# Mamba layer and expert feed-forward on one core: SiLU from ScalarE's own table, D skip as a diagonal matmul, projections moved

## Chip, cores and metric

One of the cores of a Trainium2 chip runs the whole program; no other core takes part. The metric is the device time of one execution in microseconds. The engines are TensorE (PE in the profile, its weight loads PEld), VectorE (DVE), ScalarE (ACT), GpSimd (POOL) and SyncE (SP, which here only issues transfers).

## The reference, cut to what matters

The input is 2 sequences of 2048 rows of 128 floats. A Mamba layer with residuals runs first; a layer of 8 experts (each row goes through one of them) follows and is not touched by the change.

```
xz = layer_norm(x) @ in_proj_w                 # 128 -> 512
u, z = xz[..., :256], xz[..., 256:]
u = silu(depthwise_causal_conv(u, conv_w, conv_b))      # 4 taps
dt, Bm, Cm = split(u @ x_proj_w)               # 8, 16, 16 columns
delta = softplus(dt @ dt_proj_w + dt_proj_b)   # 256 channels
A = -exp(A_log)
h_t = exp(delta_t * A) * h_(t-1) + delta_t * Bm_t * u_t     # 256 channels x 16 states
y_t = sum over states of (h_t * Cm_t)  +  u_t * D
y = y * silu(z)
out = y @ out_proj_w
```

## The kernel before

The 4096 rows are 8 chunks (f = 0 to 7) of 512 columns; everything is float32, channels on the partitions. The 256 channels are 2 halves of 128. For the scan, the 256 x 16 channel-state pairs of a chunk are 32 tiles of 128 x 512 (k = 0 to 31): one tile holds 32 channels times 4 states; 4 tiles (J = 4) are a group `gr`, and a chunk has 8 groups. A tile k passes through

- ScalarE: `exp_tile` (L623), da = exp(delta_rep * a_rep), into a ring of 8 tiles. Tile k may only be written when scan k - 8 is done, so ScalarE is at most 8 tiles ahead of the scan.
- VectorE: `mul` (L443), dbu = w_ps * bc_rep, then `scan` (L455), the recurrence itself, into a ring `h` of 16 tiles. They are issued in pairs: two muls, two scans.
- GpSimd: h * C in place (L351), four tiles of a group behind one copy of the carries (L342).
- TensorE: `spread_w` (L760) puts w = delta * u of the next group into one of two banks `w_ps`; `sum_states` (L773, L779) sums the states of 8 tiles (a pair of groups) into the bank `y_ps` of the half. Tile scans at k = 0, 8, 16, 24 wait until `sum_states` has read the ring slots that they overwrite.

Each engine runs its own program in order. The body of chunk f also does, at fixed k or gr, the work for chunks f + 1 and f + 2: `normalise`, `norm_out`, `project_u` and `project_z` of chunk f + 2; `project_bc_dt`, `project_delta`, softplus of chunk f + 1 (ScalarE: Abs, Relu, then Exp, Identity, Ln; VectorE: `log1p_error`, L419; GpSimd: two operations, L332 and L334; VectorE: `delta_u`, L424, which makes w). Chunks 0 to 5 have this whole work ("first"), chunks 1 to 5 as a hardware loop; chunk 6 prepares only chunk 7, and so has no SiLU; chunk 7 prepares nothing.

SiLU before: ScalarE writes half of the pre-activation and its tanh (L557, L558 for u; L565 for z), and VectorE finishes it as (tanh + 1) * x: `silu_u` (L404, one operation of 128 x 1024) at k = 24 and `silu_z` (L412, two of 128 x 512) at k = 28. `gate` (L431) multiplies y by 0.5 and by the gate. ScalarE's table of functions is changed with ACT_TABLE_LOAD: to the logarithm (before L593) and back (before L558 or L623).

D skip before: ScalarE makes du = D * u (`skip`, L608, two per chunk), and every one of the four `sum_states` of a chunk adds du with two matmuls of 32 columns of the identity (L773) ahead of the sums over h (L779).

The two banks `pa` serve transposes, u, z, B/C/dt, delta and the output projection one after the other, by semaphores.

Before chunk 0 comes a prologue that prepares chunks 0 and 1 and, on VectorE, copies `a_rep` (L480).

Of the kernel before, what the change touches and what calls it, by code (L numbers as in the profile page):

```python
# [13 lines left out]
def mamba_layer(nc, x, in_proj_w, conv_w, conv_b, x_proj_w, dt_proj_w, dt_proj_b, A_log, D, out_proj_w,  # L14
# [11 lines left out]
    C = 512  # L26
# [15 lines left out]
    with ExitStack() as ctx:  # L42
# [12 lines left out]
        conv_b_half = sb("conv_b_half", [P, HALVES])  # L55
# [6 lines left out]
        d_skip = sb("d_skip", [P, HALVES])  # L62
        w_out = sb("w_out", [P, HALVES, DM])
# [36 lines left out]
        du = sb("du", [P, HALVES, C])  # L100
# [39 lines left out]
        halfbias_ready = sem("halfbias_ready")  # L140
# [30 lines left out]
        du_ready = sem("du_ready")  # L171
# [183 lines left out]
        def _(dve):  # L355
# [37 lines left out]
            v.tensor_scalar(conv_b_half[:, :], conv_b_half[:, :], 0.5, None, ALU.mult).then_inc(halfbias_ready, 1)  # L393
# [3 lines left out]

            def chunk_copy(buf, n):
                return buf[:, at(n % UZ, 1), :, :].rearrange("p o h t -> p (o h t)")

            def silu_u(n):

                dve.wait_ge(uact_done, 2 * n + 2)
                v.scalar_tensor_tensor(out=chunk_copy(u, n), in0=chunk_copy(zg, n), scalar=1.0, in1=chunk_copy(u, n),  # L404
                                       op0=ALU.add, op1=ALU.mult).then_inc(u_ready, 1)

            def silu_z(n, banks=pa):

                for half in range(HALVES):
                    z = zg[:, at(n % UZ, 1), half, :].rearrange("p o t -> p (o t)")  # L410
                    dve.wait_ge(zact_done, 2 * n + half + 1)
                    v.scalar_tensor_tensor(out=z, in0=z, scalar=1.0, in1=banks[half][:, :],  # L412
                                           op0=ALU.add, op1=ALU.mult).then_inc(zg_done, 1)
# [8 lines left out]
            def delta_u(n):  # L422
                dve.wait_ge(delta_ready, n + 1)
                v.tensor_tensor(w[:, at(n % 2, 1), :, :].rearrange("p o h t -> p (o h) t"), delta[:, :, :],  # L424
                                u[:, at(n % UZ, 1), :, :].rearrange("p o h t -> p (o h) t"), ALU.mult).then_inc(w_ready, 1)

            def gate(f, half):
                dve.wait_ge(nsum_done, 4 * f + 2 * half + 2)
                if half == 0 and (not isinstance(f, int) or f >= 1):
                    dve.wait_ge(op_done, f)  # L430
                v.scalar_tensor_tensor(out=yg[:, half, :], in0=y_ps[half][:, :], scalar=0.5,  # L431
                                       in1=zg[:, at(f % UZ, 1), half, :].rearrange("p o t -> p (o t)"),
                                       op0=ALU.mult, op1=ALU.mult).then_inc(yg_done, 1)
# [24 lines left out]
            silu_u(0)  # L458
# [16 lines left out]
            silu_z(0, y_ps)  # L475
# [39 lines left out]
        def _(act):  # L515
# [4 lines left out]
            for dst, src in ((conv_b_half, conv_b), (dt_bias, dt_proj_b), (d_skip, D)):  # L520
# [29 lines left out]
            def tanh_u(n, half):  # L550
                pre = u[:, at(n % UZ, 1), half, :].rearrange("p o t -> p (o t)")
                th = zg[:, at(n % UZ, 1), half, :].rearrange("p o t -> p (o t)")
                act.wait_ge(consts_ready, 1)
# [3 lines left out]
                a.activation(pre, pa[1 - half][:, :], ACT.Identity, scale=0.5, bias=conv_b_half[:, half:half + 1])  # L557
                a.activation(th, pa[1 - half][:, :], ACT.Tanh, scale=0.5,  # L558
                             bias=conv_b_half[:, half:half + 1]).then_inc(uact_done, 1)

            def tanh_z(n, half, banks=pa):
                act.wait_ge(consts_ready, 1)
                act.wait_ge(zmm_done, 2 * n + half + 1)
                act.wait_ge(u_ready, n + 1)
                a.activation(zg[:, at(n % UZ, 1), half, :].rearrange("p o t -> p (o t)"), banks[half][:, :],  # L565
                             ACT.Tanh, scale=0.5).then_inc(zact_done, 1)
# [17 lines left out]
            def softplus_logs(n):  # L584
# [7 lines left out]
                a.activation(delta[:, :, :], e[:, :, :], ACT.Identity, bias=1.0).then_inc(one_plus_ready, 1)  # L592
                a.activation(ln[:, :, :], e[:, :, :], ACT.Ln, bias=1.0).then_inc(ln_ready, 1)  # L593
# [35 lines left out]
            act.wait_ge(halfbias_ready, 1)  # L629
            tanh_u(0, 0)  # L630
            tanh_u(0, 1)
# [835 lines left out]
```

## Time and profile before

| | |
|---|---|
| median of 3 runs (lowest to highest) | 732.43 us (732.2 to 733.0) |
| span of the profiled execution | 726.2 us |
| median less that span (start and end around it) | 6.2 us |
| VectorE busy | 618.8 us, 85% of the span |
| TensorE, GpSimd, ScalarE busy | 495.9, 493.1, 384.5 us |
| prologue, up to the first mul of chunk 0 | 0 to 57.2 us |
| chunks 0 to 7, first mul to last scan | 57.2 to 560.0 us |
| last gate, output projection, expert layer | 560.0 to 726.2 us |

The profile has no time of its own for the profiled execution, only its span; the times are of other executions of the same program. A share of busy time over the whole span mixes three stages: the chunks, where VectorE works without pause, the prologue, and the expert layer.

### The profile page before, as it was taken

Reading aid. Unit: us, or ns where it says so; the run is one execution under the profiler, and the core shown is the slowest. Engines: PE = TensorE matmul, PEld = TensorE weight load, DVE = VectorE, ACT = ScalarE, POOL = GpSimd, SP = SyncE. Lnnn points to the kernel's source line nnn. Section 1 sums busy time; section 2 is a strip of 40 time slices with the busy share of each in tenths; the row PEclk is TensorE's granted clock in tenths of the full one; section 3 lists DMA queues with packets and bytes.
Section 4 is the critical chain, followed back from the end, with each engine's and each line's share of the span. In section 5 each row is a group of like instructions: output and inputs, shape, how many; then the busy total and the mean of one; then the engine's idle time right before and its main releaser. Section 6 shows DMA issues by size and latency. Waiting matters only on the chain. (4 is left out here: it accounts for less than half of the span.)

```text
span 726.2 us, 9367 instructions
## 1 busy us (share of the span) xinstructions
PE 495.9 (68%) x2095; PEld 238.9 (33%) x2095; DVE 618.8 (85%) x1015; ACT 384.5 (53%) x674; POOL 493.1 (68%) x460
## 2 busy tenths in 40 slices
PE   0775758785784777588667857657885633888874
PEld 0332212231231223122222311222352222888864
DVE  3369999999999999999999999999999474555553
ACT  1369845664684567468556736754543100555542
POOL 5503795788679668867966886796767363477774
PEclk9997988998998899798989989796899755899997
DMA  6084422604312250442225047322602088878760
GB/s 171 4 155 107 90 64 56 117 9 103 88 35 58 61 116 5 102 87 42 54 65 116 1 104 187 59 53 64 232 0 100 22 299 222 307 261 297 287 226 19
DMA packets 45964, 80.69 MB, mean 111 GB/s; under 512 B 9005, under 2 KB 18545, under 8 KB 45680
## 3 DMA queue, kind: packets, MB, share of 16 engines
q1 hardware_dynamic: 41408, 74.67, 38.6%
q0 software_dynamic: 2496, 4.76, 2.5%
q10 hardware_dynamic: 2032, 0.95, 0.6%
q8 instruction: 9, 0.15, 0.1%
q14 instruction: 19, 0.16, 0.1%
HBM read 31.46 MB, written 9.45 MB: 56 GB/s over the span
## 5 line engine op out<-in xcount | busy, mean ns | idle before, releaser
L351 POOL TENSOR_TENSOR h<-h,bc_rep 128x512 f32<-128x512 f32 x256 | 330.8, 1323 | 10.7 <-POOL carry L342 2.9
L455 DVE TENSOR_TENSOR_SCAN h<-da,carry,dbu 128x512 f32<-128x512 f32 x256 | 312.2, 1259 | 0.6 <-PE y_ps L779 0.6
L623 ACT ACTIVATE da<-delta_rep,a_rep 128x512 f32<-128x512 f32 x256 | 177.9, 718 | 140.1 <-DVE h L455 139.9
L760 PE MATMUL w_ps<-w,spread 128*128 (+1 forms) x128 | 85.6, 756 | 123.6 <-DVE dbu L443 123.5
L443 DVE TENSOR_TENSOR dbu<-w_ps,bc_rep 128x512 f32<-128x512 f32 x256 | 162.8, 680 | 0.0
L779 PE MATMUL y_ps<-h,gather 128*32 128x512 f32 x512 | 124.5, 631 | 0.0
L342 POOL COPY carry<-h 128x4 f32 (+1 forms) x64 | 18.0, 281 | 137.2 <-DVE h L455 137.2
L760 PEld LDWEIGHTS w_ps<-w,spread 128*128 128x128 f32 x128 | 22.1, 215 | 165.4 <-issue 88.5
L779 PEld LDWEIGHTS y_ps<-h,gather 128*32 128x32 f32 x512 | 32.4, 121 | 98.6 <-issue 98.6
L724 PE MATMUL pa<-xn_t,w_tap 128*128 (+1 forms) x128 | 61.7, 629 | 1.0 <-ACT xn_t L547 1.0
L1129 POOL DMA_INDIRECT out<-done_rows,id_out x39 | 39.6, 1015 | 20.9 <-DVE done_rows L1277 11.4
L1118 POOL DMA_INDIRECT rows<-x_rows,id_in x39 | 38.1, 977 | 21.6 <-issue 10.4
L773 PE MATMUL y_ps<-du,ident 128*32 128x512 f32 x128 | 46.9, 822 | 8.0 <-POOL h L351 8.0
L1395 PE MATMUL f_bank<-xhat_t,now 128*128 128x128 f32 x312 | 46.8, 298 | 1.3 <-ACT xhat_t L1312 1.3
L1406 PE MATMUL f_bank<-now,hidden_t 128*128 128x128 f32 x312 | 44.6, 290 | 0.0
L1256 DVE TENSOR_SCALAR xhat<-rows 128x128 f32<-128x128 f32 x39 | 14.3, 367 | 34.0 <-DMA rows<-x_rows,id_in 33.8
L1312 ACT ACTIVATE xhat_t<-f_bank,now 128x128 f32<-128x128 f32 x39 | 17.8, 457 | 46.8 <-PE f_bank L1384 46.2
L1395 PEld LDWEIGHTS f_bank<-xhat_t,now 128*128 128x128 f32 x312 | 41.9, 209 | 2.0 <-issue 1.9
L1406 PEld LDWEIGHTS f_bank<-now,hidden_t 128*128 128x128 f32 x312 | 41.2, 205 | 0.0
L724 PEld LDWEIGHTS pa<-xn_t,w_tap 128*128 128x128 f32 x128 | 25.8, 203 | 34.4 <-issue 33.0
L1328 ACT ACTIVATE hidden_t<-f_bank,now 128x128 f32<-128x128 f32 x78 | 24.4, 363 | 23.8 <-PE f_bank L1395 23.4
L1265 DVE TENSOR_SCALAR hidden_t<-f_bank,now 128x128 f32<-128x128 f32 x78 | 23.7, 346 | 9.2 <-PE f_bank L1395 8.9
(190 smaller groups left out, 615.4 us busy)
## 6 DMA issues: line engine op xcount, KB each, us to landing
now<-record SPq DMA_DIRECT2D x39, 579.0 KB, 4.0
bc_rep<-bc_scratch SPq DMA_DIRECT2D x32, 512.0 KB, 10.4
delta_rep<-delta SPq DMA_DIRECT2D x256, 64.0 KB, 2.0
record<-w_turned SPq DMA_DIRECT2D x2, 2048.0 KB, 11.2
x_rows<-x_ext SPq DMA_DIRECT2D x4, 532.0 KB, 8.6
x_ext<-in_L_attn_x SPq DMA_DIRECT2D x4, 512.0 KB, 9.8
xn_t<-in_L_ffn_W SPq DMA_DIRECT2D x1, 2048.0 KB, 9.5
w_turned<-xn_t SPq DMA_DIRECT2D x1, 2048.0 KB, 14.1
```

The costliest lines, as they stand in the source:

```text
L351: g.tensor_tensor(hk, hk, c_rep, ALU.mult).then_inc(hc_done, 1)
L443: v.tensor_tensor(dbu[k % 2][:, :], w_ps[gr % 2][:, :], bc_rep[:, at(f % 2, 1), j, :].rearrange("p o t -> p (o t)"), ALU.mult).then_inc(mu ...
L455: v.tensor_tensor_scan(h[:, k % H_RING, :], da[:, k % DA_RING, :], dbu[k % 2][:, :], carry[:, at(slot(f), 1), k], ALU.mult, ALU.add).then_ ...
L623: a.activation(da[:, k % DA_RING, :], delta_rep[:, gr, :], ACT.Exp, scale=a_rep[:, gr, j:j + 1]).then_inc(exp_done, 1)
L724: last = t.matmul(pa[1 - half][:, :], w_tap[:, k, P * half:P * half + P], xn_t[:, xn_cols(n, k)], start=(k == 0), stop=(k == TAPS - 1))
L760: t.matmul(w_ps[gr % 2][:, :], spread[:, q, :], w[:, at(f % 2, 1), half, :].rearrange("p o t -> p (o t)"), start=True, stop=True).then_inc ...
L773: t.matmul(y_ps[half][DG * q:DG * q + DG, :], ident[:, DG * q:DG * q + DG], du[:, half, :], start=True, stop=False)
L779: last = t.matmul(y_ps[half][DG * q:DG * q + DG, :], gather[:, :], h[:, k % H_RING, :], start=False, stop=(j == J - 1))
L1118: g.indirect_dma_start(out=rows[:, u, :], out_offset=None, in_=x_rows, in_offset=IndexOn(id_in[:, i:i + 1], 0)).then_inc(rows_in[u], 16)
L1129: g.indirect_dma_start(out=out, out_offset=IndexOn(id_out[:, i:i + 1], 0), in_=done_rows[:, i % RING, :], in_offset=None, bounds_check=T - ...
L1395: last = t.matmul(bk[2 + 2 * half + u % 2][:, P * c:P * c + P], now[:, u, W1_AT + f0:W1_AT + f0 + P], xhat_t[:, u % 2, :], start=True, sto ...
L1406: last = t.matmul(bk[6 + u % 2][:, 0:D], hidden_t[:, u % 2, P * c:P * c + P], now[:, u, W2_AT + D * c:W2_AT + D * c + D], start=(c == 0), ...
```

## The change

- u: one Silu activation per half (with the bias) in place of Identity, Tanh and VectorE's operation; z: one Silu per half in place of Tanh and VectorE's operation. `u_ready` now counts halves and is signalled by ScalarE.
- All of it happens in one visit of ScalarE at k = 18: softplus's logarithm (moved from k = 16 to k = 18), load of the Silu table, u half 0, u half 1, z half 0, z half 1, load of the Exp table. Loads are written out by hand: three per chunk instead of two in chunks 0 to 5.
- `project_u` goes from gr 2 and 4 to gr 1 and 2, `project_z` from gr 6 to gr 3, behind `sum_states(f, 0)`.
- D skip: two diagonal matrices `diag_d` are made once; `sum_states` of an even pair begins the bank with one matmul of 128 columns from u; the odd pairs add nothing, and `skip` is gone.
- `base_out` goes from k = 20 to k = 12, `x1_out` from k = 26 to k = 28.

Its core, cut:

```
 dve:
-            silu_u(0)
...
             delta_u(0)
-            silu_z(0, y_ps)
             dve.wait_ge(arep_mm, 1)
...
             last.then_inc(arep_ready, 1)
-            silu_u(1)
-            silu_z(1)
+            dve.wait_ge(arep_ready, 1)
...
-                    if first and k == 24:
-                        silu_u(f + 2)
                     if k == 26:
                         gate(f, 0)
-                    if first and k == 28:
-                        silu_z(f + 2)
 act:
+            def silu_u(n, half):
                 act.wait_ge(umm_done, 2 * n + half + 1)
                 if not isinstance(n, int) or n >= UZ:
                     act.wait_ge(yg_done, 2 * (n - UZ) + half + 1)
+                a.activation(u[:, at(n % UZ, 1), half, :].rearrange("p o t -> p (o t)"), pa[half][:, :],
+                             ACT.Silu, bias=conv_b_col[:, half:half + 1]).then_inc(u_ready, 1)
+
+            def silu_z(n, half, banks=pa):
                 act.wait_ge(zmm_done, 2 * n + half + 1)
...
+                             ACT.Silu).then_inc(zg_done, 1)
...
                 a.activation(delta[:, :, :], e[:, :, :], ACT.Identity, bias=1.0).then_inc(one_plus_ready, 1)
+                a.preload_act_table_set("natural_log")
                 a.activation(ln[:, :, :], e[:, :, :], ACT.Ln, bias=1.0).then_inc(ln_ready, 1)
...
-                    if k == 7:
-                        skip(f, 0)
-                    if k == 19:
-                        skip(f, 1)
...
-                    if second and k == 16:
+                    if second and k == 18:
                         softplus_logs(f + 1)
...
+                    if first and k == 18:
+                        to_silu()
+                        silu_u(f + 2, 0)
+                        silu_u(f + 2, 1)
+                        silu_z(f + 2, 0)
+                        silu_z(f + 2, 1)
+                    if second and k == 18:
+                        to_exp()
 pe:
             def project_u(n, half):
                 pe.wait_ge(xn_ready, n + 1)
                 if not isinstance(n, int) or n >= 1:
-                    pe.wait_ge(dact_done, 2 * n + half - 1)
+                    pe.wait_ge(dact_done, 2 * n)
...
             def project_z(n, banks=pa):
-                pe.wait_ge(uact_done, 2 * n + 2)
                 for half in range(HALVES):
-                    if half == 1 and (not isinstance(n, int) or n >= 3):
-                        pe.wait_ge(x1_done, n - 2)
+                    if banks is pa:
+                        pe.wait_ge(u_ready, 2 * n + half + 1)
...
             def sum_states(f, pair):
                 half = pair // 2
-                pe.wait_ge(hc_done, K * f + 8 * pair + 8)
                 if pair % 2 == 0:
...
-                for q in (2 * (pair % 2), 2 * (pair % 2) + 1):
-                    t.matmul(y_ps[half][DG * q:DG * q + DG, :], ident[:, DG * q:DG * q + DG], du[:, half, :],
+                    t.matmul(y_ps[half][:, :], diag_d[:, half, :], u[:, at(f % UZ, 1), half, :].rearrange("p o t -> p (o t)"),
                              start=True, stop=False)
+                pe.wait_ge(hc_done, K * f + 8 * pair + 8)
```

On ScalarE, the middle of chunk 0 (da are the exponentials of the scan, e, delta and ln the softplus of chunk 1, u and zg the SiLU of chunk 2). Before:

```order
L623 ACTIVATE da<-delta_rep,a_rep 128x512 x8
L586 ACTIVATE e<-ln 128x1024
L592 ACTIVATE delta<-e 128x1024
L593 ACT_TABLE_LOAD
L593 ACTIVATE ln<-e 128x1024
L557 ACTIVATE u<-pa1,conv_b_half 128x512
L558 ACT_TABLE_LOAD
L558 ACTIVATE zg<-pa1,conv_b_half 128x512
L623 ACTIVATE da<-delta_rep,a_rep 128x512 x3
L608 ACTIVATE du<-u,d_skip 128x512
```

The same place after the change:

```order
L594 ACTIVATE da<-delta_rep,a_rep 128x512 x10
L563 ACTIVATE e<-ln 128x1024
L569 ACTIVATE delta<-e 128x1024
L570 ACT_TABLE_LOAD
L571 ACTIVATE ln<-e 128x1024
L526 ACT_TABLE_LOAD
L535 ACTIVATE u<-pa0,conv_b_col 128x512
L535 ACTIVATE u<-pa1,conv_b_col 128x512
L542 ACTIVATE zg<-pa0 128x512
L542 ACTIVATE zg<-pa1 128x512
L529 ACT_TABLE_LOAD
L594 ACTIVATE da<-delta_rep,a_rep 128x512 x13
```

Four activations and a third load stand together between two exponentials; the pieces that stood at k = 19, 24 and 30 are gone.

On TensorE, groups 0 to 5 of chunk 0 (w_tap is the projection of u, win that of z, both for chunk 2; spread is `spread_w`, gather the sum over states). Before:

```order
L760 MATMUL w_ps1<-w,spread 128x512
L724 MATMUL pa1<-xn_t,w_tap 128x512 x4
L760 MATMUL w_ps0<-w,spread 128x512
L773 MATMUL y_ps0<-du,ident 32x512 x2
L779 MATMUL y_ps0<-h,gather 32x512 x8
L760 MATMUL w_ps1<-w,spread 128x512
L724 MATMUL pa0<-xn_t,w_tap 128x512 x4
L760 MATMUL w_ps0<-w,spread 128x512
L773 MATMUL y_ps0<-du,ident 32x512 x2
L779 MATMUL y_ps0<-h,gather 32x512 x8
```

After:

```order
L698 MATMUL pa0<-xn_t,w_tap 128x512 x4
L735 MATMUL w_ps1<-w,spread 128x512
L698 MATMUL pa1<-xn_t,w_tap 128x512 x4
L735 MATMUL w_ps0<-w,spread 128x512
L746 MATMUL y_ps0<-u,diag_d 128x512
L753 MATMUL y_ps0<-h,gather 32x512 x8
L706 MATMUL pa0<-xn_t,win 128x512
L706 MATMUL pa1<-xn_t,win 128x512
L735 MATMUL w_ps1<-w,spread 128x512
L735 MATMUL w_ps0<-w,spread 128x512
```

Both projections of u are early, z follows the first sum, and the second sum has lost its D matmuls.

On VectorE, the end of the prologue (delta and w belong to chunk 0, `a_rep` to all chunks, the last row is the first mul of chunk 0). Before:

```order
L419 SCALAR_TENSOR_TENSOR delta<-delta,ln 128x1024
L471 TENSOR_TENSOR delta<-e,delta 128x1024
L473 TENSOR_TENSOR delta<-delta,relu 128x1024
L424 TENSOR_TENSOR w<-delta,u 128x1024
L412 SCALAR_TENSOR_TENSOR zg<-zg,y_ps 128x512 x2
L480 COPY a_rep<-dbu 32x4 x32
L404 SCALAR_TENSOR_TENSOR u<-zg,u 128x1024
L412 SCALAR_TENSOR_TENSOR zg<-zg,pa 128x512 x2
L443 TENSOR_TENSOR dbu<-w_ps,bc_rep 128x512 x2
```

After:

```order
L398 SCALAR_TENSOR_TENSOR delta<-delta,ln 128x1024
L451 TENSOR_TENSOR delta<-e,delta 128x1024
L453 TENSOR_TENSOR delta<-delta,relu 128x1024
L404 TENSOR_TENSOR w<-delta,u 128x1024
L459 COPY a_rep<-dbu 32x4 x32
L424 TENSOR_TENSOR dbu<-w_ps,bc_rep 128x512 x2
```

Five operations on gates and u no longer stand between w and the first mul.

## Rows read from the trace of the kernel before

**Rows 1.** The page: span, and busy time of each engine.
```profile
span 726.2 us, 9367 instructions
PE 495.9 (68%) x2095; PEld 238.9 (33%) x2095; DVE 618.8 (85%) x1015; ACT 384.5 (53%) x674; POOL 493.1 (68%) x460
```

**Rows 2.** Busy time by stretch: chunk 6, then chunk 2, first mul to first mul.
```profile
439.84:501.46 61.62, 41.03 (x158) 14.55 (x157) 61.62 (x70) 36.50 (x55) 47.67 (x42) 0.83 0.42 97
184.36:248.23 63.87, 45.77 (x153) 15.85 (x152) 63.87 (x72) 39.08 (x60) 48.63 (x42) 0.89 0.30 67
```

**Rows 3.** All waits of DVE from 57 to 560 us: total, times, longest.
```profile
DVE h L455 <- PE y_ps L779: 0.6, 1, 0.6
```

**Rows 4.** Timeline of DVE in chunk 2: start, duration, engine, line, operation.
```profile
203.87 2.44 DVE L455 TENSOR_TENSOR_SCAN h<-da,carry,dbu 128x512 f32<-128x512 f32 x2
...
219.83 2.44 DVE L455 TENSOR_TENSOR_SCAN h<-da,carry,dbu 128x512 f32<-128x512 f32 x2
...
229.26 1.63 DVE L404 SCALAR_TENSOR_TENSOR u<-zg,u  x1
230.81 1.28 DVE L443 TENSOR_TENSOR dbu<-w_ps,bc_rep 128x512 f32<-128x512 f32 x2
...
234.37 1.51 DVE L424 TENSOR_TENSOR w<-delta,u 128x1024 f32 x1
...
239.96 1.25 DVE L412 SCALAR_TENSOR_TENSOR zg<-zg,pa 128x512 f32 x2
241.13 1.28 DVE L443 TENSOR_TENSOR dbu<-w_ps,bc_rep 128x512 f32<-128x512 f32 x2
```

**Rows 5.** Timeline of POOL in chunk 2, then POOL and DVE in chunk 6.
```profile
224.87 4.94 POOL L351 TENSOR_TENSOR h<-h,bc_rep 128x512 f32<-128x512 f32 x4 [0.15 <-POOL carry L342]
229.76 1.18 POOL L342 COPY carry<-h 128x4 f32 x1
...
485.50 5.92 POOL L351 TENSOR_TENSOR h<-h,bc_rep 128x512 f32<-128x512 f32 x4
...
488.21 2.09 DVE L424 TENSOR_TENSOR w<-delta,u 128x1024 f32<-128x1024 f32 x1
```

**Rows 6.** Timeline of ACT in chunk 2, then a group of ACT by form.
```profile
201.67 1.04 ACT L586 ACTIVATE e<-ln 128x1024 f32<-128x1024 f32 x1
...
204.20 1.28 ACT L593 ACT_TABLE_LOAD   x1
205.50 1.06 ACT L593 ACTIVATE ln<-e 128x1024 f32<-128x1024 f32 x1
...
L558 ACT ACTIVATE zg<-pa,conv_b_half 128x512 f32 x10 | 6.8, 682 | 0.1
```

**Rows 7.** Timeline of PE in chunk 2: sums of pairs 0 and 2.
```profile
207.05 4.23 PE L779 MATMUL y_ps<-h,gather 128*32 128x512 f32 x16
...
241.58 4.04 PE L779 MATMUL y_ps<-h,gather 128*32 128x512 f32 x16
```

**Rows 8.** Timeline of the prologue, ACT's last u and DVE.
```profile
28.97 0.69 ACT L557 ACTIVATE u<-pa,conv_b_half 128x512 f32<-128x512 f32 x1 [2.15 <-PE pa L724]
...
30.26 1.23 DVE L404 SCALAR_TENSOR_TENSOR u<-zg,u 128x1024 f32<-128x1024 f32 x1 [7.16 <-ACT zg L558]
...
46.23 1.23 DVE L424 TENSOR_TENSOR w<-delta,u 128x1024 f32<-128x1024 f32 x1
...
48.57 5.46 DVE L480 COPY a_rep<-dbu 32x4 f32<-32x4 f32 x32
...
57.23 1.29 DVE L443 TENSOR_TENSOR dbu<-w_ps,bc_rep 128x512 f32<-128x512 f32 x2
```

**Rows 9.** The first bc_rep transfers, issued 35.8 to 37.2 us.
```profile
DMA to landing us min/median/max: 5.6/10.7/14.0
```

**Rows 10.** Timeline of PE behind the last scan: sum of pair 3.
```profile
565.48 1.92 PE L773 MATMUL y_ps<-du,ident 128*32 128x512 f32 x4 [8.00 <-POOL h L351]
...
567.18 5.07 PE L779 MATMUL y_ps<-h,gather 128*32 128x512 f32 x16
```

More of the change, by code:

```diff
@@ L62, in mamba_layer @@
         d_skip = sb("d_skip", [P, HALVES])
+        diag_d = sb("diag_d", [P, HALVES, P])
         w_out = sb("w_out", [P, HALVES, DM])
@@ L396, in _ @@
             variances(1, EARLY, BLOCKS)
[L398 to L413, printed above, removed]
             def log1p_error(n):
@@ L548, in norm_out, with to_silu, to_exp @@
                              bias=b_col[:, :]).then_inc(xn_ready, 1)
[L550 to L553, printed above, removed]
+            def to_silu():
+                a.preload_act_table_set("silu_and_others")
+            def to_exp():
+                a.preload_act_table_set("exp_and_others")
+            def silu_u(n, half):
                 act.wait_ge(umm_done, 2 * n + half + 1)
@@ L556, in tanh_u @@
                     act.wait_ge(yg_done, 2 * (n - UZ) + half + 1)
[L557 to L562, printed above, removed]
+                a.activation(u[:, at(n % UZ, 1), half, :].rearrange("p o t -> p (o t)"), pa[half][:, :],
+                             ACT.Silu, bias=conv_b_col[:, half:half + 1]).then_inc(u_ready, 1)
+            def silu_z(n, half, banks=pa):
                 act.wait_ge(zmm_done, 2 * n + half + 1)
-                act.wait_ge(u_ready, n + 1)
+                if not isinstance(n, int) or n >= UZ:
+                    act.wait_ge(yg_done, 2 * (n - UZ) + half + 1)
                 a.activation(zg[:, at(n % UZ, 1), half, :].rearrange("p o t -> p (o t)"), banks[half][:, :],
-                             ACT.Tanh, scale=0.5).then_inc(zact_done, 1)
+                             ACT.Silu).then_inc(zg_done, 1)
             def bc_out(n):
@@ L628, in _ @@
             normalise(1)
-            act.wait_ge(halfbias_ready, 1)
-            tanh_u(0, 0)
-            tanh_u(0, 1)
+            to_silu()
+            silu_u(0, 0)
+            silu_u(0, 1)
+            to_exp()
             bc_out(0)
@@ L635, in _ @@
             softplus_logs(0)
-            tanh_z(0, 0, y_ps)
-            tanh_z(0, 1, y_ps)
-            tanh_u(1, 0)
-            tanh_u(1, 1)
+            to_silu()
+            silu_z(0, 0, y_ps)
+            silu_z(0, 1, y_ps)
+            silu_u(1, 0)
+            silu_u(1, 1)
+            for half in range(HALVES):
+                last = a.activation(diag_d[:, half, :], ident[:, :], ACT.Identity, scale=d_skip[:, half:half + 1])
+            last.then_inc(diag_ready, 1)
             act.wait_ge(small_mm, 1)
             a.activation(small_t[:, :, :].rearrange("p i e -> p (i e)"), y_ps[0][:, 0:3 * E], ACT.Identity).then_inc(small_ready, 1)
-            tanh_z(1, 0)
-            tanh_z(1, 1)
+            silu_z(1, 0)
+            silu_z(1, 1)
+            to_exp()
             act.wait_ge(arep_ready, 1)
@@ L721, in project_u @@
                 if not isinstance(n, int) or n >= 1:
-                    pe.wait_ge(dact_done, 2 * n + half - 1)
+                    pe.wait_ge(dact_done, 2 * n)
                 for k in range(TAPS):
-                    last = t.matmul(pa[1 - half][:, :], w_tap[:, k, P * half:P * half + P], xn_t[:, xn_cols(n, k)],
+                    last = t.matmul(pa[half][:, :], w_tap[:, k, P * half:P * half + P], xn_t[:, xn_cols(n, k)],
                                     start=(k == 0), stop=(k == TAPS - 1))
@@ L860, in body @@
                         sum_states(f - 1, 3)
-                    if first and gr == 2:
-                        project_u(f + 2, 0)
-                    if first and gr == 4:
-                        project_u(f + 2, 1)
+                    if first and gr in (1, 2):
+                        project_u(f + 2, gr - 1)
+                    if gr >= 3 and gr % 2:
+                        sum_states(f, (gr - 3) // 2)
+                    if first and gr == 3:
+                        project_z(f + 2)
                     if finish and gr == 4:
                         if first:
-                            pe.wait_ge(uact_done, 2 * f + 5)
+                            pe.wait_ge(zg_done, 2 * f + 6)
                         elif second:
@@ L873, in body @@
                         project_out(f - 1)
-                    if gr >= 3 and gr % 2:
-                        sum_states(f, (gr - 3) // 2)
-                    if first and gr == 6:
-                        project_z(f + 2)
                     if not first:
```

47 lines of the change are left out of this document (18 added, 29 removed).

## The prediction

> **What bounds the kernel now.** I read the page's busy times first: VectorE is busy 618.8 of 726.2 us, TensorE and GpSimd near 495, ScalarE 384.5 [rows 1]. That is an average over stages, so the next view is the list of VectorE's waits between 57 and 560 us: one wait of 0.6 us in 503 us [rows 3]. The busy times by stretch say the same of single chunks: VectorE is busy for 63.87 of the 63.87 us of chunk 2 and 61.62 of the 61.62 us of chunk 6, TensorE at most 46, GpSimd 49, ScalarE 39 [rows 2]. So in the chunks the time is the sum of VectorE's operations, and a microsecond taken from it is won once per chunk, as long as no other engine comes too late. The timeline of the prologue shows a second path: SiLU of chunk 0, softplus, w, the copies of `a_rep`, SiLU of chunk 1, first mul at 57.23 [rows 8]. The third place is behind the last scan, where TensorE adds the last states while all wait [rows 10].
>
> **VectorE in chunks 0 to 5.** `silu_u` (L404) holds the engine from 229.26 to the next mul at 230.81, 1.55 us; the two of `silu_z` from 239.96 to 241.13, 1.17 us [rows 4]. Together 2.72 us per chunk that leave VectorE. `gate` stays one operation of the same operands and size. If that were all, six chunks would give 16.3 us.
>
> But chunk 6 already runs without any SiLU, and there w (L424) takes 2.09 us, not 1.51 as in chunk 2 [rows 4, 5]. The timeline of GpSimd explains it. Its four products of a group take 4.94 us, 1.235 each. In chunk 6 w starts 2.71 us behind the start of GpSimd's group: two products are over, the third has 1.00 us to go. If w must let that one end and then takes 1.09 us of its own, it lasts 2.09. The same sum holds for L404 in chunk 2: it starts 4.39 us behind GpSimd's start at 224.87, so the fourth product has 0.55 left; 0.55 + 1.09 = 1.64, and the row says 1.63 [rows 4, 5].
> The Trainium skill (SBUF — State Buffer, Who interferes with whom) has the rule for it: an operation of VectorE with two inputs in SBUF and a GpSimd operation that reads SBUF share a port pair that is locked for the whole instruction, so the second waits until the first is through. By that rule the trace agrees with these two rows.
> After the change w of chunk 2 starts 1.55 us earlier, at 232.82. GpSimd's group before it ends at 229.81 as now, and the carry copy no longer waits behind L404 (that one shows 1.18 us), so the next group starts some 0.3 us later, at 230.1: w starts 2.7 us into it, just as in chunk 6. I take 2.09 us: 0.58 us of the 2.72 go back. Left are 2.14; chunk 6 against chunk 2 as a whole is 2.25 shorter [rows 2]. I take 2.2, the middle; six chunks give **13.2 us**. Bounds: 2.14 and 2.72 per chunk, and up to 3.1 if w caught no product at all (1.09 us).
>
> **ScalarE's visit at k = 18**, the work that must hide. The costs: from the start of e to the start of ln 3.83 us, ln 1.06, so 4.9 for the logarithm part [rows 6]. A table load is 1.28 us, and ln starts 1.30 behind the start of its load [rows 6]. Silu does not occur in the trace; its nearest row is Tanh with a bias column from the same banks, 0.68 us [rows 6]. Bounds: nothing, which changes nothing since VectorE sets the time, and twice that, as if it were evaluated in two passes; I take 0.68. z cannot start before TensorE has projected it into the bank that u has just left, some 0.6 us; two u, this gap, two z: 3.3 us. The visit: 4.9 + 1.3 + 3.3 + 1.3 = 10.8 us.
> The cover: exponential 18 may start when scan 10 is done, 1.2 into the pair at 203.87, so at 205.1; it ends at 205.7, the visit at 216.5, exponential 19 at 217.2. VectorE wants it for scan 19, the second of the pair at 219.83, at 221.0. **3.8 us are to spare**, and Silu at twice the cost (2.7 more) still fits. With that cover gone, each microsecond beyond it costs six. What queues behind the visit is every exponential from 19 on; ScalarE then makes one in 0.6 us against VectorE's 1.8 per tile and catches up in a few tiles. VectorE needs ln for L419 at k = 18, some 6 us behind its end, so moving the logarithm two tiles costs nothing.
> The Trainium skill (ScalarE: Activation LUTs, What ACT_TABLE_LOAD costs) speaks against this change: it gives each switch 1.28 us and a drain of 1.38 more. With three switches the visit would be 4.1 us longer than by the row and miss scan 19 by some 0.3 us per chunk. The row with ln at 1.30 behind the load shows no such drain, so my sum has none.
>
> **TensorE.** Its wait for the h products moves behind the D matmul; the sum of pair 0 in chunk 2 ends at 211.3 [rows 7], with the diagonal matmul in place of four narrow ones I leave that as it is (from nothing to the 1.92 us that the narrow ones take in [rows 10]). z is wanted when u half 0 is done, at 205.7 + 4.9 + 1.3 + 0.7 = 212.6: it is just free. `project_out` then waits for z's activations, to about 215; it has until the spread of the next group, several microseconds. The tightest later is the sum of pair 2, which ends at 245.6 [rows 7] against scan 0 of chunk 3 at 248.23 + 1.2: 3.8 us to spare, of which 1.2 go, because `silu_z` lay behind the point where that sum starts. 2.6 remain. The odd pairs lose their D matmuls; so the one wait of VectorE, 0.6 us in chunk 7, should go: **0.6 us**.
>
> **Prologue.** u of chunk 0 is ready at 30.26 + 1.23 = 31.49 now. With one Silu in place of L557 it would be at 28.97 + 0.69 = 29.66: 1.83 us, on the path to w [rows 8]. The load back to Exp lies beside the B/C projection. Between the end of w (47.46) and the copies lie 1.11 us of `silu_z(0)`, between the end of the copies (54.03) and the first mul 3.20 us of SiLU for chunk 1 and its wait [rows 8]. Sum **6.1 us**; first mul at 51.1. Two things could come late. The last bc_rep transfer lands at latest at 37.2 + 14.0 = 51.2 [rows 9], 1.83 earlier after the change, so 49.4, 1.7 us before the mul. ScalarE has behind its ln two loads, six activations of 0.68 and two short ones for `diag_d`, about 7.6 us, while VectorE has four operations of 1.23 and 5.46 of copies, 10.4 us; ScalarE's waits for TensorE must fit into 2.8.
>
> **Behind the last scan.** The sum of pair 3 starts at 565.48 with D's matmuls, and the products start at 567.18 [rows 10]. 1.7 us go, but TensorE has sat idle for 8.0 us before, and the matmuls in front are the slow ones of the row pair; the products will then be the slow ones. I take **1.0**, bounds 0.7 and 1.7. The expert layer is the same.
>
> **Sum.** 13.2 + 6.1 + 0.6 + 1.0 = 20.9 us. The profiled span of 726.2 becomes 705.3; the median of the runs is 6.2 above the span, which I keep: 732.4 - 20.9 = **711.5 us**.
>
> **Rivals.**
> - All is hidden, as summed: 711.5, own range 710.0 to 713.0. Chance 0.70.
> - w misses GpSimd's products. It starts only 0.24 us into the third; a shift by more than that the other way lets it go first. Six times 0.58 to 1.0: 705.5 to 708. For it: the margin is small. Against: all shifts come from the same operations, and chunk 6 is exactly this order. 0.10.
> - The visit of ScalarE outlasts its cover: a pause at each table load, or z late behind the sum of pair 0. With 1.4 us more per load each chunk waits 0.3 us and the prologue loses 1 to 2: 714 to 716; a z late by another microsecond adds 6. Against it stands the 1.30 row. 0.10. The Trainium skill's drain (same section) is this case.
> - The prologue gives back 1 to 5 us, by ScalarE's or bc_rep's lateness: 712.5 to 716.5. 0.07.
> - Slower than before: the same visit, but so long that scan 19 waits in each of six chunks more than all gains. The point of decision is 20.9 / 6 = 3.5 us of wait, so a visit 7.3 us longer than 10.8, for instance Silu at 2.5 us in place of 0.68. Above 734. No row is near that. 0.03.
>
> **How the numbers follow.** About 0.2% (1.5 us) is what runs can tell from no change. The first four cases are all faster: 0.97; the last gives slower 0.02 and, at its edge, same 0.01. The range leaves out the far end of the second case and the tails of the third and fifth: 707.5 to 715.0.
>
> **What would show it.** VectorE without idle time from about 51 to 539 us; chunk 2 of 61.6 to 61.8 us; w at 2.1 us in chunks 0 to 6; three loads, four Silu of 0.6 to 0.7 us in one visit under 11 us, and the next exponential at least 3 us before its scan; first mul near 51.1. I am wrong if scan 19 shows a wait for ScalarE, if scan 0 waits for `sum_states`, or if w is at 1.1 to 1.5 us.

## The result and the profile after

The changed kernel takes 705.74 us (median of 4 runs, 704.62 to 706.85) against 732.32 us (4 runs, 731.14 to 733.0) of the kernel before beside it: ratio 0.9647, 95% interval 0.9628 to 0.9666, so faster by 26.6 us. Forecast were 711.5 us and a range of 707.5 to 715.0. The sign was right, the gain was 5.8 us larger than said, and the time lies 1.8 us below the range.

The page of the kernel after, to hold against [rows 1]:

```profile
span 702.9 us, 9101 instructions
PE 483.1 (69%) x1999; PEld 237.5 (34%) x1999; DVE 599.1 (85%) x990; ACT 379.7 (54%) x653; POOL 486.9 (69%) x460
```

VectorE lost 19.7 us of work and is still 85% busy. All waits of VectorE from 45 to 545 us are one, the same as in [rows 3]:

```profile
DVE h L436 <- PE y_ps L753: 0.6, 1, 0.6
```

Chunk 2 by the busy times by stretch (us; then PE, PEld, DVE, ACT, POOL busy; granted clock), beside the second of [rows 2]:

```profile
172.57:234.25 61.68, 44.74 (x142) 16.00 (x141) 61.68 (x69) 38.30 (x57) 47.66 (x42) 0.86 0.32 69
```

61.68 us, all of them VectorE's; 61.6 to 61.8 had been named. It is now as long as chunk 6. The reason why not all of the 2.72 us per chunk came is in the two timelines of chunk 2, VectorE's w and GpSimd's products beside it, to be held against [rows 4, 5]:

```profile
221.01 2.09 DVE L404 TENSOR_TENSOR w<-delta,u 128x1024 f32 x1
```

```profile
218.31 5.92 POOL L348 TENSOR_TENSOR h<-h,bc_rep 128x512 f32<-128x512 f32 x4
```

w starts 2.70 us behind GpSimd (2.7 was said) and takes 2.09 us. GpSimd waits in its turn: this group takes 5.92 us where one without w takes 4.94.

ScalarE's visit in chunk 2, by its timeline:

```profile
194.01 1.04 ACT L563 ACTIVATE e<-ln 128x1024 f32<-128x1024 f32 x1
...
196.55 1.28 ACT L570 ACT_TABLE_LOAD   x1
197.84 1.06 ACT L571 ACTIVATE ln<-e 128x1024 f32<-128x1024 f32 x1
198.92 1.28 ACT L526 ACT_TABLE_LOAD   x1
200.21 1.27 ACT L535 ACTIVATE u<-pa,conv_b_col 128x512 f32 x2
202.19 0.60 ACT L542 ACTIVATE zg<-pa 128x512 f32 x1 [0.71 <-PE pa L706]
203.05 0.60 ACT L542 ACTIVATE zg<-pa 128x512 f32 x1 [0.26 <-PE pa L706]
203.67 1.28 ACT L529 ACT_TABLE_LOAD   x1
204.96 5.09 ACT L594 ACTIVATE da<-delta_rep,a_rep 128x512 f32<-128x512 f32 x8
```

From the start of e to the first exponential behind it the visit lasts 10.95 us (10.8 said). Silu costs 0.6 to 0.7 us, what Tanh cost. Exponential 19 ends near 205.7; scan 19, the second of the pair that starts at 208.03, is due at 209.2. So 3.5 us are to spare, not the 3.8 of the prediction.

The prologue by the timeline, ScalarE and VectorE apart, the answer to [rows 8]:

```profile
15.05 0.23 ACT L506 ACTIVATE a_neg<-a_log 128x32 f32<-128x32 f32 x1 [5.16 <-DMA w_dt<-in_L_attn_dt_proj_w]
27.68 0.69 ACT L535 ACTIVATE u<-pa,conv_b_col 128x512 f32<-128x512 f32 x1 [2.75 <-PE pa L698]
```

```profile
43.11 1.22 DVE L404 TENSOR_TENSOR w<-delta,u 128x1024 f32<-128x1024 f32 x1
44.25 5.46 DVE L459 COPY a_rep<-dbu 32x4 f32<-32x4 f32 x32
49.74 1.30 DVE L424 TENSOR_TENSOR dbu<-w_ps,bc_rep 128x512 f32<-128x512 f32 x2
```

And the place behind the last scan, TensorE's timeline against [rows 10]:

```profile
544.96 4.99 PE L753 MATMUL y_ps<-h,gather 128*32 128x512 f32 x16 [8.00 <-POOL h L348]
```

**Span against span.** By stages, from the profiled executions (the first mul; VectorE's first operation behind the last scan at 559.95 before and 539.42 after; the expert layer's first `f_stats` at 577.30 and 554.99):

| stage | before | after | gain | forecast |
|---|---|---|---|---|
| prologue | 57.23 | 49.74 | 7.5 | 6.1 |
| chunks | 502.72 | 489.68 | 13.0 | 13.2 + 0.6 |
| behind the last scan | 17.35 | 15.57 | 1.8 | 1.0 |
| expert layer | 148.9 | 147.9 | 1.0 | 0 |
| span | 726.2 | 702.9 | 23.3 | 20.9 |

The spans say 23.3 us, the medians 26.6. Each column is one execution, and stages differ from one execution to the next by some 3 us, as the experiments show. The gap between 23.3 and 26.6 is what the first experiment is about.

### The profile page after: what moved, and what is told of

Same layout as the page of the kernel before. It is cut to its first block and busy times, and to the rows that moved or that the text cites. A ratio compares the mean times of both kernels' runs of the same rounds, so it can differ in the third digit from the quotient of the medians.

```text
span 702.9 us, 9101 instructions
## 1 busy us (share of the span) xinstructions
PE 483.1 (69%) x1999; PEld 237.5 (34%) x1999; DVE 599.1 (85%) x990; ACT 379.7 (54%) x653; POOL 486.9 (69%) x460
## 5 line engine op out<-in xcount | busy, mean ns | idle before, releaser
L594 ACT ACTIVATE da<-delta_rep,a_rep 128x512 f32<-128x512 f32 x256 | 175.2, 717 | 132.9 <-DVE h L436 132.2
L339 POOL COPY carry<-h 128x4 f32 (+1 forms) x64 | 12.0, 188 | 127.3 <-DVE h L436 127.3
L753 PEld LDWEIGHTS y_ps<-h,gather 128*32 128x32 f32 x512 | 28.6, 118 | 110.8 <-issue 95.7
L698 PE MATMUL pa<-xn_t,w_tap 128*128 (+1 forms) x128 | 59.5, 611 | 1.6 <-ACT xn_t L522 1.0
L1366 PE MATMUL f_bank<-xhat_t,now 128*128 128x128 f32 x312 | 44.4, 287 | 1.3 <-ACT xhat_t L1283 1.3
L1283 ACT ACTIVATE xhat_t<-f_bank,now 128x128 f32<-128x128 f32 x39 | 17.9, 458 | 49.1 <-PE f_bank L1355 48.4
L1377 PE MATMUL f_bank<-now,hidden_t 128*128 128x128 f32 x312 | 41.9, 278 | 0.0
L1366 PEld LDWEIGHTS f_bank<-xhat_t,now 128*128 128x128 f32 x312 | 39.5, 198 | 2.0 <-issue 1.9
L1377 PEld LDWEIGHTS f_bank<-now,hidden_t 128*128 128x128 f32 x312 | 38.3, 193 | 0.1
L698 PEld LDWEIGHTS pa<-xn_t,w_tap 128*128 128x128 f32 x128 | 24.2, 194 | 34.7 <-issue 33.4
L1355 PE MATMUL f_bank<-f_ident,xhat 128*128 128x128 f32 x39 | 12.4, 319 | 25.4 <-DVE xhat L1227 25.2
```

The costliest lines, as they stand in the source:

```text
L594: a.activation(da[:, k % DA_RING, :], delta_rep[:, gr, :], ACT.Exp, scale=a_rep[:, gr, j:j + 1]).then_inc(exp_done, 1)
L698: last = t.matmul(pa[half][:, :], w_tap[:, k, P * half:P * half + P], xn_t[:, xn_cols(n, k)], start=(k == 0), stop=(k == TAPS - 1))
L753: last = t.matmul(y_ps[half][DG * q:DG * q + DG, :], gather[:, :], h[:, k % H_RING, :], start=False, stop=(j == J - 1))
L1366: last = t.matmul(bk[2 + 2 * half + u % 2][:, P * c:P * c + P], now[:, u, W1_AT + f0:W1_AT + f0 + P], xhat_t[:, u % 2, :], start=True, sto ...
L1377: last = t.matmul(bk[6 + u % 2][:, 0:D], hidden_t[:, u % 2, P * c:P * c + P], now[:, u, W2_AT + D * c:W2_AT + D * c + D], start=(c == 0), ...
```

## The experiments

Each was timed beside the kernel before on the same chip (medians 731.67, 732.13 and 733.28 us in the three groups of runs). Where two kernels of different groups are compared, the difference of their medians is given; since the kernel before moved by up to 1.6 us between groups, such a difference is uncertain by about as much. The letters that stand in some expectations are theories: P, the profiled execution of before was a quick one; L, w waits for the product that GpSimd has under way; W, a later w makes the sum over states late; D, each table load brings a drain of its own; K, the B/C projection of the prologue runs at the lower clock because TensorE stood idle ahead of it.

**The kernel before, once more**, without an edit.

> The kernel before, unchanged. The profiled execution that the sum stood on had a span of 726.2 us, while the timed ones took 731 to 733; all four executions of the changed kernel took 1.75 us more than their span. Theory P (that one execution was a quick one): the time is span + 1.7 to 1.8 here too, the spans lie between 729 and 731, and a profile of one of these shows the same 61.6 and 63.9 us per chunk but a longer prologue or expert layer. Theory Q (the surroundings of the span cost this kernel 6.2 us and the changed one 1.75): spans of 726 with times of 732.

Measured: 731.75 us (12 runs, 729.83 to 734.44), ratio 1.0003 (0.9988 to 1.0019). Here each execution has a span beside its time, and they differ by 1.7 to 1.9 us; so it is in the kernel after (702.9 to 704.62). The profiled execution of before, with its span of 726.2, must then have taken about 728.0 us, an estimate: less than any run of before (the lowest of all was 729.18). The page, VectorE's longest wait in the chunks, and its timeline in the prologue:

```profile
span 731.0 us, 9367 instructions
```

```profile
DVE h L455 <- PE y_ps L779: 2.6, 1, 2.6
```

```profile
48.62 1.22 DVE L424 TENSOR_TENSOR w<-delta,u 128x1024 f32<-128x1024 f32 x1
...
59.62 1.29 DVE L443 TENSOR_TENSOR dbu<-w_ps,bc_rep 128x512 f32<-128x512 f32 x2
```

The wait in chunk 7 is 2.6 us, not 0.6, and the first mul is 2.4 us later than in [rows 8]. The two stages in which the profiled execution was quick are two that the change works on.

Why the wait differs can be read from TensorE in chunk 7, where it also makes small matmuls for the scores of the expert layer (`small_t`). One row of them and the busy times of the stretch that they fill, first in the profile that the prediction used, then in `before_again`:

```profile
521.51 0.61 PE L823 MATMUL pa<-small_t,w 128*128 128x8 f32 x4 [0.47 <-ACT w L651]
518.80:522.30 3.50, 2.54 (x20) 2.02 (x20) 3.50 (x6) 2.91 (x6) 2.33 (x2) 1.00 0.55 234
```

```profile
525.08 1.02 PE L823 MATMUL pa<-small_t,w 128*128 128x8 f32 x4 [0.47 <-ACT w L651]
521.20:526.40 5.20, 4.25 (x19) 3.43 (x18) 5.20 (x8) 2.50 (x5) 2.67 (x4) 0.50 0.40 167
```

The granted clock is 1.00 in the one and 0.50 in the other, and the sum over states that VectorE waits for starts 485.3 and 487.5 us behind the first mul. This stretch ran at 0.50 in four of the five profiles with narrow D matmuls (waits of 2.6, 2.6, 2.6 and 3.3 us; 0.6 in the fifth, the one of the prediction). Of the seven with the diagonal only the kernel after had it (wait 0.6 us); the others did not wait there. Whether the diagonal makes the slow stretch rarer, or what starts it, no run here shows.

**Gate ahead of w, in both kernels.** The exchange moves w by one operation against GpSimd's products.

```
+                    if k == 26:
+                        gate(f, 0)
                     if second and k == 26:
                         delta_u(f + 1)
-                    if k == 26:
-                        gate(f, 0)
```

(in the kernel before the condition of the gate is the same). The kernel before:

> The kernel before, with gate(f, 0) ahead of delta_u(f + 1) at k = 26: w starts 0.6 us later against GpSimd's products. Theory L (w waits for the product in flight, then takes 1.09 us): in chunks 0 to 5 it starts 3.87 us into the group, 0.17 into the fourth product, so it takes 2.15 instead of 1.51, and in chunk 6 it starts 0.84 into the third, so 1.49 instead of 2.09: 6 x 0.64 - 0.60 = 3.2 us slower. Theory F (w's length is fixed by the chunk, not by when it starts): same time, w unchanged.

Measured: 734.57 us, ratio 1.0035 (1.0016 to 1.0054), 2.9 us more than its neighbour (3.2 said). VectorE's timeline of chunk 2:

```profile
173.91 0.66 DVE L431 SCALAR_TENSOR_TENSOR yg<-y_ps,zg 128x512 f32<-128x512 f32 x1
174.49 2.15 DVE L424 TENSOR_TENSOR w<-delta,u 128x1024 f32 x1
```

w of 1.51 us [rows 4] became 2.15 in chunks 0 to 5, and in chunk 6 it went from 2.09 to 1.54, with no other edit. The kernel after:

> The changed kernel with the same exchange. Theory L: w takes 1.49 instead of 2.09 us in chunks 0 to 6, 7 x 0.6 = 4.2 us faster than the changed kernel, about 701.5. Theory F: no difference.

Measured: 703.16 us (702.87 to 704.43), ratio 0.962 (0.9604 to 0.9636), 2.6 us below the changed kernel in the medians, 2.0 by the ratios (about 701.5 said). All five runs are below all four of the changed kernel. GpSimd, then VectorE, in chunk 2:

```profile
217.20 5.93 POOL L348 TENSOR_TENSOR h<-h,bc_rep 128x512 f32<-128x512 f32 x4
```

```profile
219.87 0.65 DVE L412 TENSOR_TENSOR yg<-y_ps,zg 128x512 f32<-128x512 f32 x1
220.45 1.55 DVE L404 TENSOR_TENSOR w<-delta,u 128x1024 f32 x1
```

w starts 3.25 us behind GpSimd's start. Three products of 1.235 end at 3.71, so 0.46 is left, and 0.46 + 1.09 = 1.55, as the row says. The stage of the chunks shrank by 4.7 us: 7 x 0.54 = 3.8 by w, and the wait of 0.6 us is gone too, since TensorE's clock did not fall in chunk 7. Behind the last scan this profile has 16.2 us instead of 15.6, and the expert layer 150.5 instead of 147.9. The code of the expert layer is the same in all twelve profiles, and they have 147.4 to 150.5 us for it: such a difference between two profiles says nothing of the edit.

w alone takes 1.19 to 1.23 us (in the prologue, and in the next experiment); the 1.09 of the sum is what remains of it once a product has held it up. The same sum holds for another operation of VectorE with two inputs in SBUF, `log1p_error` (L398). In chunk 2 of the changed kernel, VectorE and then GpSimd:

```profile
205.06 1.85 DVE L398 SCALAR_TENSOR_TENSOR delta<-delta,ln 128x1024 f32<-128x1024 f32 x1
```

```profile
202.10 5.94 POOL L348 TENSOR_TENSOR h<-h,bc_rep 128x512 f32<-128x512 f32 x4
```

It starts 2.96 us into the group, 0.75 of the third product is left, and 0.75 + 1.09 = 1.84. In the prologue it takes 1.23 us. So up to 0.6 us per chunk may still lie there, an estimate from these rows; no run tried it.

**w two tiles later**, at k = 28 in place of 26 (the kernel after, one number).

> The changed kernel with delta_u at k = 28 instead of 26, where GpSimd has just run out of products. Theory L: w takes 1.2 us, 0.87 less in seven chunks, 6.1 us faster, about 699.6. Rival W: TensorE's spread and sum of pair 2 now start 2.7 us later and end after scan 0 of the next chunk is due (they have some 4 us to spare at the fast TensorE clock, 2 at the slow one), so a wait for y_ps stands at k = 0 and part is given back.

Measured: 703.81 us, ratio 0.9618 (0.9601 to 0.9634), 1.9 us below the changed kernel; 6.1 had been said, so theory L failed on the time and rival W came true. w by its line, and the wait:

```profile
L404 DVE TENSOR_TENSOR w<-delta,u x8: 1189/1191/1225, 44.2 to 471.3; 128x1024 f32 x5, 128x1024 f32<-128x1024 f32 x3
```

```profile
DVE h L436 <- PE y_ps L753: 3.9, 7, 0.6
```

w is free of GpSimd (1.19 us, as in the prologue), 0.9 us less in each of seven chunks, 6.3 in all. But the next group's spread is later, and TensorE's sum before the next chunk with it: seven waits of scan 0, 3.9 us, take most of it back. That leaves 2.4 us, near the 1.9 of the medians.

**Only the D skip.** First the changed kernel with the D skip of before (du by `skip`, two narrow matmuls in each pair, TensorE's wait for the products ahead of them):

```
+                pe.wait_ge(hc_done, K * f + 8 * pair + 8)
                 if pair % 2 == 0:
...
-                    t.matmul(y_ps[half][:, :], diag_d[:, half, :], u[:, at(f % UZ, 1), half, :].rearrange("p o t -> p (o t)"),
+                for q in (2 * (pair % 2), 2 * (pair % 2) + 1):
+                    t.matmul(y_ps[half][DG * q:DG * q + DG, :], ident[:, DG * q:DG * q + DG], du[:, half, :],
                              start=True, stop=False)
-                pe.wait_ge(hc_done, K * f + 8 * pair + 8)
```

> The changed kernel with the D skip as before (du by ScalarE, four narrow matmuls per pair). Theory: D's part is worth only what lies behind the last scan, 1.7 to 1.8 us, since TensorE has room in the chunks; about 707.5 against 705.7. Rival: the narrow matmuls delay z in ScalarE's visit or scan 0, then a wait shows in every chunk and the loss is 4 us or more.

Measured: 709.72 us, ratio 0.9694 (0.967 to 0.9718), 4.0 us above the changed kernel (1.8 expected; the rival named 4 us, but with a wait in every chunk, and there is one wait). Then the reverse, the kernel before with the new D skip alone:

> The kernel before with nothing but the diagonal D matmul. Theory: 1.7 us faster (behind the last scan), the chunks unchanged at 63.9. Rival: nothing measurable, or the 0.6 us wait in chunk 7 goes as well (2.3).

Measured: 728.29 us, ratio 0.9947 (0.9917 to 0.9976), 3.8 us less (1.7 expected, 2.3 by the rival). The D skip was forecast at 1.6 us (0.6 for the wait of chunk 7, 1.0 behind the last scan). VectorE's wait in the first of them, with the narrow matmuls:

```profile
DVE h L436 <- PE y_ps L762: 2.6, 1, 2.6
```

With them in, this wait is 2.6 us; with the diagonal it is 0.6 in the changed kernel. In both profiles the stretch in chunk 7 runs at the clock of 0.50, so 2.0 us is what the diagonal is worth there at that clock. In `b_dskip` the clock did not fall and there is no wait, 2.6 us less than in `before_again`. Behind the last scan `b_dskip` has this sum, against 5.20 us in `before_again` with 1.7 us of narrow matmuls ahead of it:

```profile
567.71 5.64 PE L770 MATMUL y_ps<-h,gather 128*32 128x512 f32 x16 [9.16 <-POOL h L351]
```

The stage there is 1.3 us shorter than in `before_again` (16.2 and 17.5); the changed kernel is 1.8 us shorter than `a_narrow_d` (15.6 and 17.4). So 2.6 + 1.3 = 3.9 and 2.0 + 1.8 = 3.8 us stand beside 3.8 and 4.0 of the medians.

**More table loads in the visit**, in the changed kernel: to Exp and back once (two loads), and four times (eight loads), behind the first `to_silu()`.

```
                         to_silu()
+                        to_exp()
+                        to_silu()
                         silu_u(f + 2, 0)
```

> The changed kernel with two more table loads in ScalarE's visit (to Exp and back to Silu), in chunks 0 to 5. Theory C (a load costs 1.28 us and no more, and 3.8 us are to spare): the visit is 2.6 us longer, no wait on VectorE, same time. Rival D (a load has a drain of 1.4 us that the trace hides elsewhere): visit 5.3 us longer, 1.5 us of wait per chunk, 9 us slower.

Measured: 710.04 us, ratio 0.9704 (0.9678 to 0.973), 4.3 us more. I had said no change, so this failed. VectorE's waits for ScalarE, and then ScalarE and the scan that waits, chunk 2:

```profile
DVE h L436 <- ACT da L594: 4.3, 6, 0.9
```

```profile
200.99 1.28 ACT L526 ACT_TABLE_LOAD   x1
202.28 1.28 ACT L529 ACT_TABLE_LOAD   x1
203.57 1.28 ACT L526 ACT_TABLE_LOAD   x1
...
207.79 0.60 ACT L542 ACTIVATE zg<-pa 128x512 f32 x1 [1.66 <-PE pa L708]
209.20 0.60 ACT L542 ACTIVATE zg<-pa 128x512 f32 x1 [0.81 <-PE pa L708]
```

```profile
211.97 1.28 DVE L436 TENSOR_TENSOR_SCAN h<-da,carry,dbu 128x512 f32<-128x512 f32 x1 [0.62 <-ACT da L594]
```

The loads stand 1.29 us apart: three in a row without the drain of 1.38 us that the Trainium skill gives each switch (ScalarE: Activation LUTs, What ACT_TABLE_LOAD costs). The first of them starts as ln ends, at 200.99. The loads cost 2.57 us. But the waits for z grew from 0.71 and 0.26 to 1.66 and 0.81 us, since TensorE took longer over z. Its rows for z in chunk 2, in the changed kernel and here:

```profile
200.95 1.98 PE L706 MATMUL pa<-xn_t,win 128*128 x4 [1.46 <-ACT u L535]
```

```profile
205.61 3.48 PE L708 MATMUL pa<-xn_t,win 128*128 x4 [4.03 <-ACT u L535]
```

The same four matmuls took 1.5 us more behind a longer gap; the granted clock is 0.67 over 206 to 210 us here, 1.00 over 200 to 204 in the changed kernel. So the visit grew by 4.07 us. Less the 0.62 us of wait in the row, 3.45 were covered.

> Eight more loads. Theory C: the visit is 10.3 us longer than now, 3.8 are covered, so 6.5 us of wait on VectorE in each of six chunks, 39 us slower, about 745. If the cover is larger because ScalarE's first exponentials come just in time one by one, somewhat less. Rival D: 21 us longer, 17 us per chunk, 100 us slower.

Measured: 756.12 us, ratio 1.0333 (1.0306 to 1.036), 50.4 us more (39 said). All waits of VectorE for ScalarE, six of them:

```profile
DVE h L436 <- ACT da L594: 50.6, 6, 8.7
```

Eight loads 10.3 us, z 1.6 us, less the slack of 3.5: 8.4 us per chunk, and 50.6 / 6 = 8.4. Two visits of different length thus give the slack of 3.5 us that the rows of the changed kernel gave.

**TensorE's gap in the prologue.** In the first of these kernels, the kernel before, z of chunk 0 is projected ahead of the B/C projection, to fill the time in which TensorE waits for u:

```
             project_u(0, 1)
+            project_z(0, y_ps)
             project_bc_dt(0)
...
             project_delta(0, first=True)
-            project_z(0, y_ps)
```

> The kernel before, with the projection of z of chunk 0 moved ahead of the B/C projection in the prologue, so that TensorE works while ScalarE and VectorE make SiLU of u. Theory K (in three of four profiles of this TensorE order its granted clock falls in that gap of 2.7 us, and the B/C projection takes 3.6 us at half clock instead of 2.0): the projection takes 2.0 us in this profile and w starts 16.4 - 1.6 = 14.8 us behind u; the median is 1 to 1.6 us lower. Rival N (the clock there is luck of each execution and has nothing to do with the gap): 3.6 us in most executions, no change.

Measured: 731.79 us, ratio 0.9982 (0.997 to 0.9995), 1.5 us less in the medians (1 to 1.6 said), with an interval from 0.4 to 2.2. From the first `a_neg` to the first mul its profile has 42.3 us, `before_again` 43.9. The reverse holds ScalarE up in the changed kernel, by three more activations into tiles that are written again later:

```
             silu_u(0, 0)
+            act.wait_ge(umm_done, 2)
+            for i in range(3):
+                a.activation((e[:, 0, :], e[:, 1, :], ln[:, 0, :])[i], spread[:, :, :].rearrange("p q d -> p (q d)"), ACT.Identity)
             silu_u(0, 1)
```

> The changed kernel with three idle ScalarE activations (1.9 us) ahead of the second Silu of chunk 0, so that TensorE's gap grows from 0.8 to 2.7 us as it was before the change. Theory K: the clock falls again, the B/C projection takes 3.6 us, and the first mul comes 1.9 + 1.6 = 3.5 us later; median 709.2. Rival N: 1.9 us later, 707.6, with the projection at 2.0.

Measured: 710.67 us, ratio 0.971 (0.969 to 0.9731), 4.9 us more in the medians where 709.2 us and 3.5 more had been said; in its profile the first mul is at 53.5, 3.7 us later. The other 1.2 us are not explained; they are of the size of what separates two groups of runs. TensorE's timeline, one row each of `before_again`, the kernel after, `a_hold2` and `b_z_early`:

```profile
32.30 3.61 PE L741 MATMUL pa<-u,w_xproj 128*128 128x512 f32 x4 [2.67 <-DVE u L404]
```

```profile
28.42 1.98 PE L716 MATMUL pa<-u,w_xproj 128*128 128x512 f32 x4 [0.78 <-ACT u L535]
```

```profile
30.57 3.56 PE L719 MATMUL pa<-u,w_xproj 128*128 128x512 f32 x4 [2.33 <-ACT u L535]
```

```profile
33.11 1.98 PE L742 MATMUL pa<-u,w_xproj 128*128 128x512 f32 x4 [0.96 <-DVE u L404]
```

The same four matmuls take 1.98 us behind a gap of less than 1 us, and 3.6 behind one of 2.3 to 2.7. The stretch from 30 to 36 us has a mean granted clock of 0.72 in `before_again` and `a_hold2`, 1.00 in the kernel after. The profiled execution of before was the exception: a gap of 2.68, and 1.99 us all the same. So such a gap makes the slow case likely, not certain.

## Why the prediction was right and wrong

- **VectorE in chunks 0 to 5**, 13.2 us: right. Chunk 2 lost 2.19 us, and w went from 1.51 to 2.09 us by the arithmetic with GpSimd's products that the two exchanges of gate and w confirm from both sides. The rule of the Trainium skill (SBUF — State Buffer, Who interferes with whom) agrees with them: the sum made from the rows held to 0.01 us. The rival in which w misses the products names 705.5 to 708, which holds the measured time, but it is not what happened: w did not get shorter.
- **ScalarE's visit**: right. 10.95 us, no wait of VectorE for it. Its slack was 3.5, not 3.8.
- **TensorE**: "the one wait of VectorE, 0.6 us in chunk 7, should go" failed in size. At the full clock the wait does go: 0.6 us in the profile that the prediction used, none in `b_dskip`. But four of the five profiles with narrow matmuls have a stretch at half clock there and wait 2.6 us or more, and the kernel after, with the same stretch, waits 0.6. So this term was worth 2.0 to 2.6 us, not 0.6.
- **Prologue**, 6.1 us: the terms hold, since from ScalarE's last u to the first mul it is 6.20 us less (28.26 and 22.06) where they give 6.14. Not in the sum was the B/C projection: one Silu in place of three operations shortens TensorE's gap from 2.7 to 0.8 us, and that is worth 1.6 us against `before_again`. I could not read it from the trace of before, since there the projection took 1.99 us.
- **Behind the last scan**, 1.0 with bounds 0.7 and 1.7: about right. The profile of after says 1.8, because its products took 4.99 us and those of before 5.07 [rows 10]. But over all profiles the stage is 17.4 to 17.9 us with narrow matmuls (five) and 15.6 to 16.9 with the diagonal (seven), 1.2 us apart in the middle. "The products will then be the slow ones" is not shown either way: they take 5.07 to 5.66 us with narrow matmuls ahead and 4.99 to 6.31 without.
- **The sum**: the step that failed. "The median of the runs is 6.2 above the span, which I keep" took 6.2 us as fixed time around every span. It is 1.8. The other 4.4 were stages in which the profiled execution was quicker than the median, and two of them, the prologue and chunk 7, are stages that the change shortens. So two terms came out too small: chunk 7's wait was put at 0.6 us, and the B/C projection at nothing. Experiments give for the D skip 3.8 to 4.0 us where the sum had 1.6, and 1.5 us for the projection.

By stages over all profiles of the study, with medians for the gain. "Old" and "new" are the form of the part that the row names; `b_z_early` and `a_hold2`, which change the prologue, are left out of the first row.

| stage | old | new | gain | forecast |
|---|---|---|---|---|
| prologue (4 and 6 profiles) | 57.2 to 60.1 | 49.7 to 50.9 | 9.7 | 6.1 |
| chunks less chunk 7's wait (`before_again`, after) | 502.3 | 489.1 | 13.2 | 13.2 |
| chunk 7's wait (5 and 7) | 0.6 to 3.3 | 0 to 0.6 | 2.6 | 0.6 |
| behind the last scan (5 and 7) | 17.4 to 17.9 | 15.6 to 16.9 | 1.2 | 1.0 |
| expert layer (5 and 7) | 148.3 to 149.9 | 147.4 to 150.5 | 0.2 | 0 |
| sum | | | 26.9 | 20.9 |

The medians of the runs say 26.6. Of the prologue's 9.7 us, 6.2 are the terms of the prediction and some 1.6 the B/C projection. The other 2 us are not attributed by an experiment: the weights landed earlier (first `a_neg` at 15.05 us after and 15.75 in `before_again`), and the projection of u took 8.64 us against 9.92. The latter is 8.64 to 9.91 us in the kernels with the new prologue and 9.32 to 9.97 in those with the old; how much of it belongs to the change is open.

Open: the weights landed at 14.80 to 15.07 us in the seven kernels with the new prologue and at 15.59 to 16.71 in the five with the old. In the old ones ScalarE's queue takes longer over an early issue (`before_again`, then the kernel after):

```profile
5.40 1.85 ACTq L524 DMA_DIRECT2D a_log<-in_L_attn_A_log  x1
```

```profile
5.21 0.54 ACTq L498 DMA_DIRECT2D a_log<-in_L_attn_A_log  x1
```

What in the change does this was not tried.

The best kernel of the study is the changed one with gate ahead of w: 703.16 us, 2.6 less than the change as made.

## What to carry to other kernels

Before a sum is made, ask what the profiled execution's own time is; where its span lies several microseconds under the median, look for the stages that vary (gaps of TensorE, stretches at half clock, a landing, one late wait) and forecast with the range of each, above all if the change touches them. The profile of after is one execution too: it gave 1.8 us for a stage in which the other profiles give about 1.2. Where VectorE is the bound and an operation with two SBUF inputs meets GpSimd's products, its price follows from its start against theirs: what is left of the product under way, plus nearly its own time, and exchanging two neighbours was worth 0.55 us each time here, for the better or, in the kernel before, 0.64 for the worse. Cover for a visit on another engine is best counted with its waits: loads that idle TensorE made its next matmuls longer as well, so 3.5 us of slack did not hold 2.6 us of loads.

## What the runs showed of the hardware

- Table loads in a row start 1.29 us apart, and an activation starts 1.29 to 1.30 us behind the start of its load; two extra loads cost 2.57 us.
- A gap of 2.3 to 2.7 us on TensorE, ahead of four 128 x 512 matmuls, came with 3.4 to 3.6 us in place of 1.98 for them and a mean granted clock of 0.72 in place of 1.00 over 30 to 36 us, in four of the five profiles with such a gap. In the seven with a gap of 0.8 to 1.0 us it did not come.
- Four small matmuls (`small_t`) in chunk 7 took 1.02 us at a granted clock of 0.50 and 0.61 us at 1.00, in executions of the same program. The first came with a wait of VectorE 2.0 us longer.
- Four 128 x 512 matmuls for z took 1.98 us behind a gap of 1.46 us and 3.48 us behind one of 4.03 us, in chunk 2 of the changed kernel and of `a_loads2`.
- VectorE's product w of 128 x 1024 floats, both inputs in SBUF, took 1.19 us without GpSimd's products and 1.51 to 2.15 us with them, by where it started.
- One program's executions spread over 729.2 to 734.8 us, and its profiles put the spread into places: the first mul at 57.2 or 59.6, the wait in chunk 7 at 0.6 or 2.6 us.
